# Routing inside the bodies of layer 0, deeper row loads for the expert blocks, spread gathers in layer 1

## The edit

The routing of batch b is no longer a stage of its own except for batch 7. It is cut in pieces that stand in the bodies of layer 0: statistics in the body after the batch, normalising, transposing, logits, gate, rank and the first four scatters in the next one, the other four scatters in the one after. The normalising goes from VectorE to Pool. Row tiles of the expert blocks have three slots in place of two, and Pool issues the weight loads in place of SyncE. In layer 1 the gathered rows and their places have two buffers each, and the 8 gathers of a batch stand at 8 different steps, as do the additions. The bodies of both layers are written out in place of a loop over the middle ones.

```diff
-        blk_x, blk_y, blk_hT = [[flat[:, at + (2 * m + n) * BLK:at + (2 * m + n + 1) * BLK] for n in range(2)]
-                                for m in range(3)]
-        assert at + 6 * BLK <= CAUSAL_AT[TC]
+        blk_y, blk_hT = [[flat[:, at + (2 * m + n) * BLK:at + (2 * m + n + 1) * BLK] for n in range(2)]
+                         for m in range(2)]
+        assert at + 4 * BLK <= CAUSAL_AT[TC]
+        XSLOT = 3
+        blk_x = [q_parts[:, n, :].bitcast(F32) for n in range(XSLOT)]
...
-        fetched = w1_sb[:, 0:2, :].rearrange("p n (c d) -> p (n c) d", c=TC)
+        fetched = [w1_sb[:, 2 * n:2 * n + 2, :].rearrange("p n (c d) -> p (n c) d", c=TC) for n in range(2)]
+        route_xn = [w1_sb[:, 4 + n, :].rearrange("p (c d) -> p c d", c=TC) for n in range(2)]
...
+            if ph is not outer:
+                for b in range(NB + 1):
+                    body(n + b, b % 2, b > 0, b < NB, b < NB - 1)
+                return
...
+        def routed_at(ph, i, ago):
+
+            return ph is layer[0] and i >= ago
...
             def fill_block(j):
-                e = sp.value_load(blk_expert[0:1, j:j + 1], min_val=0, max_val=E - 1)
-                wait(sp, tok["hidden"], (j - WSLOT + 1) * FC)
-                sp.dma_start(blk_w1[j % WSLOT], e_w1[0, bass.ds(e, 1), :, :].rearrange("o d f -> (o d) f"))\
-                    .then_inc(w1_loaded[j % WSLOT], 16)
-                r = sp.value_load(blk_row[0:1, j:j + 1], min_val=0, max_val=ROWS - BLK)
+                r = row_of[j] = sp.value_load(blk_row[0:1, j:j + 1], min_val=0, max_val=ROWS - BLK)
                 if j == 0:
                     sp.wait_ge(x_rows_out[0], FILLED + SCATTERED)
                     sp.wait_ge(x_rows_out[1], SCATTERED)
-                wait(sp, tok["blk_T"], j - 1)
-                sp.dma_start(blk_x[j % 2].rearrange("p (s d) -> p s d", s=2),
-                             routed[bass.ds(r, BLK), :].rearrange("(p s) d -> p s d", s=2)).then_inc(x_loaded[j % 2], 16)
+                wait(sp, tok["blk_T"], j - XSLOT + 1)
+                sp.dma_start(blk_x[j % XSLOT].rearrange("p (s d) -> p s d", s=2),
+                             routed[bass.ds(r, BLK), :].rearrange("(p s) d -> p s d", s=2)).then_inc(x_loaded[j % XSLOT], 16)
 
             def store_block(j):
-                r = sp.value_load(blk_row[0:1, j:j + 1], min_val=0, max_val=ROWS - BLK)
                 sp.wait_ge(tok["y_ready"], j + 1)
-                sp.dma_start(routed[bass.ds(r, BLK), :].rearrange("(p s) d -> p s d", s=2),
+                sp.dma_start(routed[bass.ds(row_of[j], BLK), :].rearrange("(p s) d -> p s d", s=2),
                              blk_y[j % 2].rearrange("p (s d) -> p s d", s=2)).then_inc(y_rows_out[j % 2], 16)
 
-            fill_block(0)
-            fill_block(1)
+            for j in range(XSLOT):
+                fill_block(j)
             for j in range(NBLK):
-                if j + 2 < NBLK:
-                    fill_block(j + 2)
+                if j + XSLOT < NBLK:
+                    fill_block(j + XSLOT)
                 store_block(j)
...
-            def fetch(b):
-
-                wait(pool, tok["place_now"], b + 1)
-                wait(pool, tok["finished"], b)
-                for m in range(2 * TC):
-                    pool.indirect_dma_start(out=fetched[:, m, :], out_offset=None, in_=routed[:, :],
-                                            in_offset=bass.IndirectOffsetOnAxis(ap=place_now[:, m:m + 1], axis=0))\
-                        .then_inc(tok["fetched"], 16)
+            def fetch(b, par, m):
+
+                if m == 0:
+                    wait(pool, tok["place_now"], b + 1)
+                    wait(pool, tok["finished"], b - 1)
+                pool.indirect_dma_start(out=fetched[par][:, m, :], out_offset=None, in_=routed[:, :],
+                                        in_offset=bass.IndirectOffsetOnAxis(ap=place_now[par][:, m:m + 1], axis=0))\
+                    .then_inc(rows_fetched[par], 16)
+
+            def route_rstd(b):
+
+                pool.wait_ge(tok["stats_done"], R0 + b + 1)
+                pool.tensor_scalar(var_eps2[:, :], mean_var2[:, :, 1], EPS, None, ALU.add).then_inc(tok["rstd_chain"], 1)
+                pool.wait_ge(tok["rstd_chain"], b * 3 + 1)
+                pool.tensor_tensor(rstd2[:, :], var_eps2[:, :], minus_half[:, 0:TC], ALU.pow).then_inc(tok["rstd_chain"], 1)
+
+            def route_normalise(b, piece):
+
+                t = route_xn[b % 2]
+                if piece == 0:
+                    wait(pool, x_rows_out[b % 2], b // 2 * (16 * 2 * TC) + (0 if b % 2 else FILLED) if b > 1 else 0)
+                    wait(pool, tok["xT_ready"], R0 + b - 1 if b > 1 else 0)
+                    pool.tensor_tensor(t, tokens(yr, b), mean_var2[:, :, 0:1].to_broadcast([P, TC, P]), ALU.subtract)\
+                        .then_inc(tok["rstd_chain"], 1)
+                else:
+                    pool.wait_ge(tok["rstd_chain"], b * 3 + 3)
+                    pool.tensor_tensor(t, t, rstd2[:, :].unsqueeze(2).to_broadcast([P, TC, P]), ALU.mult)\
+                        .then_inc(tok["xn_ready"], 1)
+
+            def route_before(b):
+
+                pool.wait_ge(tok["chosen"], b + 1)
+                wait(pool, tok["rank_ready"], b)
+                n = b * (TC + 1)
+                pool.tensor_copy(before[:, 0, :], before[:, TC, :]).then_inc(tok["before_chain"], 1)
+                for c in range(TC):
+                    pool.wait_ge(tok["before_chain"], n + c + 1)
+                    pool.tensor_tensor(before[:, c + 1, :], before[:, c, :], chosen[:, c, :], ALU.add)\
+                        .then_inc(tok["before_chain"], 1)
+
+            def route_gap(b):
+                pool.wait_ge(tok["gap_ready"], b + 1)
+                pool.tensor_tensor(gap_exp[:, :], e_const[:, :], gap[:, :], ALU.pow).then_inc(tok["gap_exp"], 1)
+
+            def route_scatter(b, n):
+
+                c, m = n // 2, n % 2
+                if n == 0:
+                    if b == 0:
+                        pool.wait_ge(x_rows_out[0], FILLED)
+                    pool.wait_ge(tok["place_ready"], b + 1)
+                    pool.wait_ge(tok["xn_ready"], R0 + b + 1)
+                pool.indirect_dma_start(out=routed[:, :], in_=route_xn[b % 2][:, c, :], in_offset=None,
+                                        out_offset=bass.IndirectOffsetOnAxis(ap=place_all[:, b * TC + c, m:m + 1], axis=0))\
+                    .then_inc(x_rows_out[b % 2], 16)
+
+            FETCH_STEPS = (0, 1, 2, 9, 10, 11, 14, 15)
+            SCATTER_STEPS = (12, 13, 14, 15)
+            SCATTER_STEPS_NEXT = (0, 2, 10, 11)
...
-                            if k == 9 and ph is layer[1] and cur and not (isinstance(i, int) and i >= 2 * NB - 3):
-                                fetch(i + (3 - NB))
+                            if ph is layer[1] and k in FETCH_STEPS and cur and not (isinstance(i, int) and i >= 2 * NB - 3):
+                                fetch(i + (3 - NB), 1 - q, FETCH_STEPS.index(k))
+                            if routed_at(ph, i, 2):
+                                if k < 2:
+                                    route_normalise(i - 2, k)
+                                if k == 9:
+                                    route_before(i - 2)
+                                    route_gap(i - 2)
+                                if k in SCATTER_STEPS:
+                                    route_scatter(i - 2, SCATTER_STEPS.index(k))
+                            if routed_at(ph, i, 3) and k in SCATTER_STEPS_NEXT:
+                                route_scatter(i - 3, SCATTER_STEPS_NEXT.index(k) + 4)
...
+                                route_rstd(i - 1)
...
-            route_rstd(0)
-            for b in range(NB):
-                if b + 1 < NB:
-                    route_rstd(b + 1)
-                route_gap(b)
-                route_before(b)
-                route_scatter(b)
+            pool.affine_select(out=upto, in_=upto, compare_op=ALU.is_ge, fill=0.0, base=0, pattern=[[1, E], [-1, E]],
+                               channel_multiplier=0).then_inc(s_const, 1)
+            for n in range(4, 2 * TC):
+                route_scatter(NB - 2, n)
+            route_before(NB - 1)
+            route_gap(NB - 1)
+            for n in range(2 * TC):
+                route_scatter(NB - 1, n)
+
+            pool.wait_ge(tok["table_ready"], 2)
+            for j in range(NBLK):
+                e = pool.value_load(blk_expert[0:1, j:j + 1], min_val=0, max_val=E - 1)
+                wait(pool, tok["hidden"], (j - WSLOT + 1) * FC)
+                pool.dma_start(blk_w1[j % WSLOT], e_w1[0, bass.ds(e, 1), :, :].rearrange("o d f -> (o d) f"))\
+                    .then_inc(w1_loaded[j % WSLOT], 16)
             for n in range(2):
                 pool.wait_ge(y_rows_out[n], 16 * ((NBLK + 1 - n) // 2))
-            fetch(0)
-            fetch(1)
-            fetch(2)
+            for b in range(3):
+                for m in range(2 * TC):
```

(208 more changed lines are left out.)

98 lines of the change are left out of this document (7 added, 91 removed).

## What the kernel has to compute

```python
for l in range(L):                                   # L = 2
    x = x + _attn(_ln(x, ln1_w[l], ln1_b[l]), wq[l], wk[l], wv[l], wo[l], bq[l], bk[l], bv[l], bo[l])
    h = _ln(x, ln2_w[l], ln2_b[l])
    moe = _token_moe if l % 2 == 0 else _seq_moe
    x = x + moe(h, gate_w[l], gate_b[l], e_w1[l], e_b1[l], e_w2[l], e_b2[l])
...
def _token_moe(h, gw, gb, w1, b1, w2, b2):
    cw = _combine_weights(h @ gw + gb)               # top 2 of 8 logits, softmax of the two
    out = jnp.zeros_like(h)
    for e in range(E):
        out = out + _ffn(h, w1[e], b1[e], w2[e], b2[e]) * cw[..., e:e + 1]
    return out
def _ffn(h, w1, b1, w2, b2):
    return jax.nn.gelu(h @ w1 + b1, approximate=False) @ w2 + b2     # 128 -> 512 -> 128, float32
```

## Baseline

| | |
|---|---|
| median of 3 runs | 2126.47 us (2125.37 to 2133.65) |
| profiled execution, its span | 2135.64 us, 2134.0 us |
| busy over the span | PE 75%, DVE 55%, ACT 45%, POOL 32% |
| routing of the 8 batches on the chain of waits | 933.8 to 1085.2 us |
| expert blocks | 1087 to 1474 us |
| first to last gather of layer 1 | 1476.7 to 1803.1 us |

### Its profile

How to read it: one execution, slowest core, us unless ns; L and a number is a source line. 1 busy time by engine, 2 the same in 40 slices (tenths; PEclk the granted TensorE clock), 3 DMA queues, 4 the chain that set the end, 5 groups by cost and what they waited for, 6 DMA issues and landing times.

```text
span 2134.0 us, 37286 instructions
## 1 busy us (share of the span) xinstructions
PE 1604.9 (75%) x9686; PEld 854.5 (40%) x9799; DVE 1174.9 (55%) x4024; ACT 958.4 (45%) x2082; POOL 685.9 (32%) x823
## 2 busy tenths in 40 slices
PE   4999899998798999942246666664178888998597
PEld 1233333333344444421135555554024434444375
DVE  3888788885687888823310000000077778985333
ACT  1466666667366666620022222221035555666332
POOL 5122222231444554235520000001545555442122
PEclk9899999999799999965566666676579999999798
DMA  4633333333222234000011111111333333220231
GB/s 111 169 81 80 88 87 87 93 100 85 60 62 62 61 76 91 17 20 27 26 58 52 56 51 50 50 54 44 78 70 71 71 71 70 61 61 2 57 108 53
DMA packets 95003, 142.53 MB, mean 67 GB/s; under 512 B 15351, under 2 KB 79054, under 8 KB 89934
## 3 DMA queue, kind: packets, MB, share of 16 engines
q1 hardware_dynamic: 89662, 112.27, 22.6%
q0 software_dynamic: 5152, 28.19, 3.9%
HBM read 90.44 MB, written 66.85 MB: 74 GB/s over the span
## 4 chain that ended last, share of the span: by engine, by line
PE 28%; issue 8%; POOL 7%; DMA 5%; DVE 4%; SPq 3%; ACT 1%; DVEq 0%; another core or an unknown queue 0%; ACTq 0%; POOLq 0%
PE bank L1788 7%; DMA work<-routed_rows_dram 4%; PE bank L1650 3%; PE bank L1635 3%; PE bank L1624 3%; POOL routed_rows_dram L843 3%; PE bank L1729 3%; PE bank L1736 3%; POOL w_sb L670 2%; PE bank L1803 1%; PE bank L1779 1%; PE bank L1591 1%; PE bank L1540 1%; SPq L543 1%; SPq L541 1%
## 5 line engine op out<-in xcount | busy, mean ns | idle before, releaser
L940 ACT ACTIVATE work<-bank 128x512 f32<-128x512 f32 (+3 forms) x1536 | 677.1, 492 | 458.8 <-PE bank L1635 368.9
L1624 PE MATMUL bank<-stacks 112*128 112x512 bf16 (+3 forms) x1536 | 506.0, 343 | 99.4 <-DVE row_max L1217 40.5
L1217 DVE CUSTOM_DVE_ANT_0 bank<-bank,mask_q 128x512 f32<-128x512 f32 (+3 forms) x1024 | 480.6, 510 | 117.4 <-PE bank L1624 72.2
L1635 PE MATMUL bank<-stacks 128*128 128x512 bf16 (+3 forms) x1423 | 455.8, 334 | 21.8 <-ACT work L940 12.9
L1220 DVE TENSOR_REDUCE row_max<-bank 128x1 f32<-128x512 f32 x512 | 326.5, 682 | 76.2 <-PE bank L1624 73.8
L1650 PE MATMUL bank<-work,Vt 128*32 128x512 f32 (+3 forms) x3072 | 333.2, 506 | 32.8 <-POOL work L727 26.3
L1635 PEld LDWEIGHTS bank<-stacks 128*128 128x128 bf16 x1536 | 154.0, 102 | 405.4 <-ACT work L940 306.5
L727 POOL TENSOR_SCALAR_AFFINE_SELECT work<-work 128x512 f32<-128x512 f32 x256 | 163.5, 640 | 394.5 <-ACT work L940 394.0
L1624 PEld LDWEIGHTS bank<-stacks 112*128 112x128 bf16 x1536 | 152.9, 100 | 185.2 <-DVE row_max L1217 71.2
L1429 DVE TENSOR_TENSOR work<-bank,qk_f 128x256 f32<-128x256 f32 x39 | 16.6, 425 | 377.9 <-PE bank L1788 377.9
L670 POOL DMA_INDIRECT w_sb<-routed_rows_dram,place_now x64 | 61.3, 958 | 418.2 <-DMA routed_rows_dram<-work 390.5
(11 more groups left out here) (225 smaller groups left out, 1748.2 us busy)
## 6 DMA issues: line engine op xcount, KB each, us to landing
stacks<-q_parts_dram SPq DMA_DIRECT2D x48, 384.0 KB, 5.5
stacks<-k_parts_dram SPq DMA_DIRECT2D x48, 384.0 KB, 5.8
work<-in_L_ffn_e_w_dram SPq DMA_DIRECT2D x39, 256.0 KB, 2.7
q_parts_dram<-q_parts SPq DMA_DIRECT2D x48, 192.0 KB, 2.7
w_sb<-in_L_ffn_e_w_dram SPq DMA_DIRECT2D x32, 256.0 KB, 3.0
q_parts_dram<-q_parts SPq DMA_DIRECT2D x48, 128.0 KB, 2.6
stacks<-shift SPq DMA_DIRECT2D x384, 2.0 KB
k_parts_dram<-k_parts SPq DMA_DIRECT2D x32, 192.0 KB
```

The source lines that it names most:

```text
L940: act.activation(probs(ph, step)[:, n, :], bank_k(ph, u)[:, 0:w], ACT.Exp, scale=SCALE).then_inc(s["exp_done"], 1)
L1217: dve.tensor_tensor_reduce(bank_q(ph, v)[:, 0:w], bank_q(ph, v)[:, 0:w], mask_q[:, S - w:S], 1.0, NEG, ALU.add, ALU.max, row_max[:, at:at ...
L1624: pe.matmul(bank_q(ph, v)[:, 0:w], Qs[q][h % 2][0:SHIFT_ROW, h // 2, c * P:(c + 1) * P], Ks[q][0:SHIFT_ROW, h // 2, 0:w], start=True, stop ...
L1635: pe.matmul(bank_k(ph, u)[:, 0:S - lo], Ks[q][:, h // 2, c * P:(c + 1) * P], Qs[q][h % 2][:, h // 2, lo:S], start=True, stop=True).then_in ...
```

## Expected

The prediction took three stretches outside the dense attention bodies to be bound by waits. From 2126 us it took 120 (routing), 115 (blocks) and 40 (layer 1), added 60 (layer 0): 1911, forecast as 1905 us, between 1850 and 1965.

## Timing with the edit

The edit saved 16.5% of the run time.

The changed kernel takes 1775.39 us, the median of 4 runs (1773.1 to 1781.39); the kernel before takes 2126.17 us beside it. The ratio is 0.8348 with a 95% interval of 0.832 to 0.8376: faster by 351 us. The forecast of 1905 us (1850 to 1965) had the direction and missed the size; the time lies outside its range.

The account below looks back on a forecast made before the run.

Parts of the forecast that it names:

- 7.0 us per block: Layer 0 expert blocks: TensorE's own work, 6.6 to 7.9 us, becomes the limit in place of 9.9 us; 115 us less.
- the ring: Expert blocks: a row load, 2.46 us of transfer, stands on every block's chain; three slots make it span two blocks.
- way to a slower kernel: Masks held up in layer 0 (140 us), blocks kept at 10 us, layer 1 gathers costing 40: 2186 us; slower 0.02.
- Layer 0: 60 us forecast: Layer 0 attention: seven routed bodies cost 8 us more each, from added engine work and waits, and the last 5 more.
- The routing: 120 us less forecast: Routing between layer 0 attention and expert blocks: about 150 us for eight batches; only batch 7 stays behind, about 33 us.
- Layer 1: 40 us less forecast: Layer 1 attention: spread gathers save 30 us over five bodies, gathering the first three batches with two buffers another 10.

## Afterwards

### Why the prediction missed the size

**What sets the outcome.** The expert blocks of layer 0 gave 226 of the 359 us by which the profiled span fell. Before, each block waited for its rows in a ring: store request, weight request, row request, 2.5 us of load, transpose, down, store again; 9.84 us per block, with a mean TensorE clock of 0.68. The change takes the wait away, by a third slot for the rows and by moving the weight requests from SyncE to Pool, and TensorE then does a block in 3.84 us at nearly full clock. The two parts overlap:

| us per block | SyncE asks for weights | Pool asks for weights |
|---|---|---|
| two row slots | 9.84 (kernel before) | 6.84 |
| three row slots | 4.28 | 3.84 (kernel after) |

The third slot alone gives 5.56 of the 6.00 us, Pool's requests alone 3.00, in which the mean clock rose to 0.93. So the slot is the larger cause, and nearly enough by itself; with two slots and Pool's requests the kernel takes 1893 us in place of 1775.

**The step that failed: 7.0 us per block.** The prediction named the ring rightly, and that a load one block further ahead would leave TensorE as the limit held. The size was wrong. TensorE's own work was priced at 6.6 to 7.9 us per block "at the present mix of clocks", with only a vague allowance for a higher one, and the stage at 115 us less. It needs 3.74 us per block at full clock, which the kernel after has (0.97 over the stage); 226 us less were measured. The 6.6 us were the busy time in a stage of waits, taken as the length of the work when most of it had run at half clock. The mean of 0.68 hid that, since full clock was granted mostly during the waits. The number was in the trace of before: 16 matmul records of down took 1.95 us in the first block and 3.78 us after an idle time of 3.75 us.

**How much of it is the clock.** With eight filler matmuls put into the wait of the kernel before, its requests and loads untouched, the clock went to 1.00, a block fell from 9.84 to 8.18 us and the kernel from 2127 to 2076 us. So 1.66 us of the 6.00 are there for the full clock alone. From there, 8.18 to 6.84 us is about what the weight request taken out of the ring gives (at a clock of 0.93 in place of 1.00), and 6.84 to 3.84 us the third slot. In the Trainium skill, "TensorE: Matmul & The Clock Gate", section "HAM oscillation — how this bites in real kernels", waits for a DMA between short groups of matmuls drop the clock to half, so that each next group runs slow, and reordering the loop keeps it warm. This case's trace agrees in kind (3.78 us for 16 records after the wait, 1.95 us without).

**Pool's requests for the weights.** The prediction's way to a slower kernel had among its conditions that requests from Pool keep a block at 10 us. They did the opposite: 9.84 to 6.84 us with two slots, and with three slots 14 us of kernel time in their favour. In the Trainium skill, "Trainium Kernel Development and Optimization", section "Key Constraints", requests from several engines share the same DMA engines, so a second engine only saves time of issuing. The traces agree: the median from request to landing is 2.9 us from Pool and 2.7 us from SyncE before, and what is saved is a slot of 1.1 us in SyncE's queue.

**Layer 0: 60 us forecast, 32 measured.** The prediction took 8 us per routed body and 5 more in the last. The interval between residuals grew from 43.2 to 47.9 us over seven bodies, 4.7 us and not 8, and the last body took 36.5 us in place of 35.4. The direction was right; the term was sized too high, and so was the Pool work in it: Pool's busy time in this stage grew by 89 us, 12.7 us per body and not 17. Much of it fell into time in which Pool had waited for ScalarE: those waits of the masks were 202 us in layer 0 before and are 138 us after. TensorE's busy time grew by 25 us, as forecast with 3.5 us per body. That its added work is most of the 32 us fits these numbers, but no run isolated it.

**The routing: 120 us less forecast, 130 measured.** What is left of it takes 26.6 us, not the 33 estimated. The trace shows the last scatters of batch 6 beside the gate of batch 7; no run tested how much that gives.

**Layer 1: 40 us less forecast, 40 measured**, its parts only in part shown. The prediction took 30 us from spread gathers in five bodies and 10 from gathering the first three batches with two buffers. Measured from the last store, those gathers and the normalising after them end 8 us earlier, and from the first to the last residual the layer takes 307 us in place of 328, 21 us less. The remaining 11 us lie between the two. They fit the spread gathers of the first body, but this is read from the traces, not tested. If they belong there, the two parts are 32 and 8 us against 30 and 10; if not, the match of the total is luck.

**The way to a slower kernel**, 2186 us, did not come near: neither masks held up for 20 us per body nor blocks stuck at 10 us appeared. The forecast steps sum to 215 us less (1911 us; for the 6 us down to 1905 no reason was given), the measured ones to 359 us of the span. Of the 144 us between, the blocks are 111, layer 0 is 28 and the routing 10, less 4 in the first stage and 1 in the last.

### What to carry to other kernels

Where a stage waits and its granted clock is well under 1, do not take its busy time as the floor of what remains once the wait is gone; look for the same group of instructions at full clock in the same trace and price the stage with that (here 3.74 us per block, not 7). In this ring through a load one more slot gave 5.56 us per block alone, and a request taken out of the queue 3.00 us alone; once the slot was there, the request gave only 0.44. So the worth of one remedy depends on whether the other is in place, and it takes a run of each to know it. Work of a serial stage that is spread over bodies with idle time on one engine can cost a fraction of its busy time: here a body grew by 4.7 us for 12.7 us of added busy time on Pool, 4.3 on VectorE and 3.6 on TensorE.

### What the runs showed of the hardware

Matmuls whose result nobody reads made the kernel before 51 us faster, by the clock alone. In the changed kernel with two row slots TensorE waited about 2.0 us for rows in a block and 0.5 us more before down, and was busy for only 177 of 276 us, and yet its clock was 0.93. In the kernel before it waited 2.9 us for rows and 0.2 us before down, was busy for 259 of 389 us, and its clock was 0.68: 0.50 while it worked on transposes and down, 0.99 in the window with the wait. The share of busy time does not tell the clock, since a slow clock itself raises that share.
